# A closer page bound for the first gathers, and shorter waits on TensorE's counts for all gathers

## The edit

For the six gathers of the first token tile the bound on the pages that may hold their rows falls by five. The TensorE count that a gather waits for is now derived from the number of complete pairs: for gather 0 the front count goes from step 20 to step 15; for even gathers from 6 on it is one step lower than before, for odd ones from 7 on it is the same number. The last twelve keep their condition on TensorE.

```diff
@@ -512,14 +512,14 @@
             pool.sem_inc(s_scattered, 1)
             stored = 0
             for at in range(GATHERS):
-                pages = at + E
+                pages = at + E - (TOP_K - 1 if at < TOP_K else 0)
                 complete = min(-(-pages // 2), PAIRS)
                 for pair in range(stored, complete):
                     pool.wait_ge(s_store[pair % DEEP], 16 * (pair // DEEP + 1))
                 stored = complete
                 if at >= GATH_RING:
                     pool.wait_ge(s_acc, at - GATH_RING + 1)
-                ahead = at // 2 + 18 + SOON
+                ahead = complete + (2 if at < TOP_K else SOON + 1)
                 if at >= GATHERS - 2 * TOP_K:
                     pool.wait_ge(s_front_ps, fronts(at - GATHERS + 2 * TOP_K + PAIRS - 3 + LATE))
                 elif at % 2 == 0:
```

## What the kernel has to compute

```python
xn = _layernorm(x, axis=-1)
s = attention(xn, Wq, Wk, Wv, Wo)            # softmax over channels
logits = xn @ gate_weight.T; scores = softmax(logits)
# 3 of 8 groups of experts by their maximum, then 6 of 32 experts per row, weights renormalised
combine = zeros((T, E)).at[rows, topk_idx].add(topk_weight)
for e in range(32):
    h = silu(xn @ w1[e].T) * (xn @ w3[e].T)
    y = y + combine[:, e, None] * (h @ w2[e].T)
shared = silu(xn @ sw1.T) * (xn @ sw3.T) @ sw2.T
out = x + s * silu(y + shared)
```

## Where the time went without the edit

| | |
|---|---|
| median of 3 runs | 698.83 us (692.0 to 701.09) |
| the profiled execution's own time | 694.49 us |
| its span | 692.7 us |
| TensorE matmul busy | 560.1 us (81%) |
| VectorE busy | 469.8 us (68%) |
| GpSimd busy | 388.2 us (56%) |
| ScalarE busy | 359.3 us (52%) |
| mean granted TensorE clock | 0.919 |
| gathers (L529) | 192, 189.3 us busy, 946 ns median |

### One profiled run, no edit

The page is one execution under the profiler, slowest core; times in us unless marked ns, Lnnn a source line. Parts: engine busy times, 40 slices in busy tenths (PEclk is TensorE's granted clock), DMA queues, the critical chain, the costliest instruction groups (busy, mean ns, idle before and its releaser), DMA issues.

```text
span 692.7 us, 14447 instructions
## 1 busy us (share of the span) xinstructions
PE 560.1 (81%) x4095; PEld 442.5 (64%) x4095; DVE 469.8 (68%) x1443; ACT 359.3 (52%) x606; POOL 388.2 (56%) x402
## 2 busy tenths in 40 slices
PE   7779696987897979765999988888988888888830
PEld 6566575665675666544888777767766677677620
DVE  7969758876876867912443566776766667676685
ACT  5546354645573544522555555555655656555530
POOL 1256666667667766672003555655655656565654
PEclk9879888989798989976999999999999999999975
DMA  9996978788787865943887889889888888898764
GB/s 320 413 367 215 318 250 301 263 284 293 259 272 246 294 216 186 293 148 89 208 223 253 279 259 289 279 282 296 275 282 279 265 269 266 290 284 281 224 216 131
DMA packets 117912, 181.10 MB, mean 261 GB/s; under 512 B 25552, under 2 KB 75472, under 8 KB 116944
## 3 DMA queue, kind: packets, MB, share of 16 engines
q1 hardware_dynamic: 90736, 111.44, 48.3%
q0 software_dynamic: 18432, 50.36, 23.8%
q10 hardware_dynamic: 8672, 18.38, 7.8%
HBM read 81.56 MB, written 95.42 MB: 255 GB/s over the span
## 4 chain that ended last, share of the span: by engine, by line
PE 42%; DVE 24%; issue 12%; another core or an unknown queue 10%; ACT 9%; DMA 1%; ACTq 1%; DVEq 0%; POOL 0%
PE ps L860 18%; PE ps L882 7%; PE ps L843 5%; DVE sw L1171 3%; PE ps L734 3%; PE ps L750 3%; PE ps L870 3%; DVE w_all L1088 2%; PE ps L756 2%; ACT xnT L671 1%; ACT w_all L579 1%; DVE stats L915 1%; DVE work L1190 1%; PE ps L722 1%
## 5 line engine op out<-in xcount | busy, mean ns | idle before, releaser
L529 POOL DMA_INDIRECT early<-slots_d,slot_at x192 | 189.3, 986 | 177.9 <-PE ps L860 71.6
L505 POOL DMA_INDIRECT slots_d<-work,slot_at x168 | 171.6, 1022 | 108.6 <-issue 49.0
L860 PE MATMUL ps<-w_all,xnT 128*128 x798 | 108.6, 278 | 24.7 <-issue 17.9
L677 ACT ACTIVATE work<-ps 128x256 f32<-128x256 f32 x112 | 43.8, 391 | 114.9 <-remote 91.5
L860 PEld LDWEIGHTS ps<-w_all,xnT 128*128 128x128 f16 x798 | 69.8, 99 | 49.0 <-issue 37.1
L1195 DVE CAST work<-ps 128x256 f16<-128x256 f32 x75 | 31.7, 422 | 91.3 <-remote 68.2
L692 ACT ACTIVATE early<-ps 128x512 f32<-128x512 f32 x112 | 66.7, 597 | 46.9 <-remote 23.3
L1171 DVE SCALAR_TENSOR_TENSOR sw<-early,wk,sw 128x256 f32<-128x256 f32 x160 | 77.2, 482 | 6.0 <-DMA early<-slots_d,slot_at 2.6
L671 ACT ACTIVATE xnT<-ps 128x1024 f16<-128x1024 f16 x67 | 68.8, 1028 | 3.8 <-PE ps L843 3.8
L860 PE MATMUL ps<-w_all,sw 128*128 x396 | 53.0, 278 | 19.0 <-issue 17.8
L843 PE MATMUL ps<-ident,work 128*128 128x128 f16 x796 | 62.1, 220 | 5.9 <-issue 3.7
(11 more groups left out here) (164 smaller groups left out, 992.8 us busy)
## 6 DMA issues: line engine op xcount, KB each, us to landing
slots_d<-early SPq DMA_DIRECT2D x112, 256.0 KB
work<-slots_d SPq DMA_DIRECT2D x100, 256.0 KB
slots_d<-pad SPq DMA_DIRECT2D x7, 3072.0 KB
w_all<-in_wexp ACTq DMA_DIRECT2D x7, 1536.0 KB
slots_d<-work SPq DMA_DIRECT2D x1, 5120.0 KB, 19.8
s_all<-in_x SPq DMA_DIRECT2D x8, 512.0 KB, 5.3
ysh_d<-work ACTq DMA_DIRECT2D x8, 512.0 KB
early<-ysh_d SPq DMA_DIRECT2D x32, 128.0 KB
```

Source lines behind the costliest of these rows:

```text
L505: pool.indirect_dma_start(slots_d[:, :], bass.IndirectOffsetOnAxis(ap=slot_at[:, at:at + 1], axis=0), passing[:, t, :] if b < B - 1 else s ...
L529: pool.indirect_dma_start(gath[:, at % GATH_RING, :], None, slots_d[:, :], bass.IndirectOffsetOnAxis(ap=slot_at[:, rank_of(at):rank_of(at) ...
L860: mm = pe.matmul(ps[:, 5 + p % 2, h * 2 * I:(h + 1) * 2 * I], turned_x(p)[:, x_low * HC + k, h * P:(h + 1) * P], w16[:, bass.ds(at + (w_lo ...
```

## On the chip

New time over old: 1.014, so slower.

The changed kernel takes 709.71 us (median of 10 runs, 700.02 to 715.71), against 696.98 us for the kernel before on the same chip (10 runs, 691.78 to 701.21). The ratio is 1.014, 95% interval 1.0077 to 1.0203: slower by about 1.4%, less than 2%, but clear of noise, and above the range that was forecast. The profiled execution took 709.91 us, its span is 708.2 us.

A forecast was written before the change was run, and what follows sets the result against it. TensorE was taken to bound the expert stage, with GpSimd's waits off the path. The terms summed to 0 to -1 us against runs of 692.0 to 701.09 us: predicted 698 us, range 692 to 703.

The forecast's parts named there:

- TensorE bounds the stage: Expert stage, from about 371 us: TensorE busy 57.03 of 65 us and 71.02 of 80, GpSimd only 37.73 and 48.58.
- The first six gathers come about five steps earlier: Expert stage, GpSimd's first six gathers: moved earlier by five steps of 3.25 us, some 16 us at most.
- The even gathers from number 6 on move by less than a step: Expert stage, later gathers: even ones under one step (3.25 us) earlier, odd ones wait for the same TensorE count.
- GpSimd's waits (71.6 us for TensorE) are not on the path: Expert stage: these waits shrink or shift; the consumer, VectorE's sum, waited only 2.6 us for gathered data.
- sum 0 to -1 us: Whole kernel: 2.6 us is the most earlier gathers can give back, but those waits lie in the unmoved tail.
- The strongest way to slower: DMA queues, 0.89 busy: earlier gathers delay slot loads and stores, 0.15 us in 96 steps, about 14 us; given little chance.
- The tail does not move: Last twelve gathers: old condition kept, start at 668.36 us, go out one after another until 683.83 us.

## Looking back

### Why the prediction was wrong

The main cause: while GpSimd issues gathers one behind another, TensorE's counts reach the other engines late, and the change moved GpSimd's pauses so that some counts were held for 3 to 6 us at a time. A count that fell due in mid-run then kept VectorE and ScalarE waiting for the rest of the run and about a microsecond more, and TensorE after them. The changed kernel took 709.71 us, the kernel before 696.98 us. The clearest cases, from the end of the transposes to the first instruction that waits for their count:

| gathers in the run | kernel | left of the run, us | delay, us |
|---|---|---|---|
| none | before | | 0.04 |
| 2 | before | 0.48 | 1.09 |
| 4 | only the gathers from number 6 on changed | 2.91 | 3.86 |
| 6 | changed | 4.06 | 5.39 |
| 6, moving 16 numbers a row in place of 256 | changed otherwise | 4.03 | 5.51 |
| 7 | first tile's gathers held back and let go together | 4.10 | 5.85 |

In each of these with gathers the instruction started 0.6 to 1.8 us after the run's end. Not every count is held that long. In the kernel before, the recorded updates of the front count came a median of 0.01 us after TensorE's work ahead of the first gather (22 cases) and of 1.92 us where that work ended during a run (72 cases). Of these 72, 25 came with the run still going, at most 1.8 us late, nearly all for work that had ended in the run's first 1.3 us; the other 47 came 0.6 to 1.3 us after the run's end. Some updates are missing from the trace.

So the kernel before had late counts as well. Over pairs 24 to 69 the delays from TensorE's work to VectorE's cast of the same pair add up to 72 to 76 us in all eight kernels profiled, 74.9 before and 73.9 changed. What differs is how long a single one is, and the loop's length goes with that (one execution each; an eviction is ScalarE's copy of a pair's result, one a pair, and a delay includes what VectorE had still to do itself):

| kernel | delays over 3 us, pairs 16 to 69 | longest, us | first to last eviction, us |
|---|---|---|---|
| before | 0 | 2.19 | 348.4 |
| first six gathers earlier, two per step | 0 | 2.89 | 350.6 |
| all gathers one step earlier, each with its own count | 0 | 2.66 | 351.4 |
| only the first six changed | 2 | 4.85 | 355.1 |
| first six held back and let go together | 2 | 5.85 | 355.4 |
| only the gathers from number 6 on changed | 11 | 4.07 | 360.0 |
| changed | 14 | 5.79 | 360.4 |
| changed, narrow gathers | 10 | 5.51 | 365.1 |

Point by point:

- *TensorE bounds the stage.* Right: it was busy 57.03 of 65 us. But it is bound through its counts as well, and the shares of busy time don't show how much slack these have: delays of up to 2.19 us a pair stood in the fastest loop.
- *The first six gathers come about five steps earlier.* Half right: the first went at 366.85 instead of 371.02 us, 4.2 us earlier and not 16, since it had to wait for the store of a pair (7.0 us earlier if both are counted from the eviction of pair 0). By then the lowered counts had all been reached, so the six had nothing left to pause for and left in one run of 7.25 us. That this would happen could be read from the diff and the one wait of 53.4 us for a store. Changed alone, this part gave a ratio of 1.011; with these six earlier but at two per step it was 1.0046, and the loss between pairs 16 and 24 was gone (24.4 us, 24.8 before).
- *The even gathers from number 6 on move by less than a step.* True as arithmetic, but this hid what happened to the wait. Gather 8 waited for the front count of step 24 and now waits for that of step 23. Gather 7 waits for the first product of pair 26, which TensorE computes in step 23, behind that very front. So gather 8's wait is always met already, and from there on only every second gather can pause for TensorE. Changed alone, this part gave 1.0133. Coming earlier is not what cost: with all gathers one step earlier, each waiting for a fresh count, the ratio was 0.9973 (0.9929 to 1.0018).
- *GpSimd's waits (71.6 us for TensorE) are not on the path, since only VectorE's sum uses the gathers, so shrinking or moving them costs nothing; sum 0 to -1 us.* This is the step that failed: it put the effect of the gathers' timing on the other engines at nothing. The sums waited for gathered data as little as before (3.1 us, 2.6 before), but the waits, as pauses between gathers, decided when TensorE's counts came through. They did not even shrink (79.7 us behind transposes and first products, 74.4 before); they moved, and single delays grew from at most 2.19 to 5.79 us. The loop went from 24.8 to 31.5 us between pairs 16 and 24 and from 63.8 to 69.8 us between 24 and 44, and the time rose by 12.7 us.
- *The strongest way to slower, given little chance: the gathers' data crowd the DMA queues and cost 14 us.* About the right size for the wrong reason, which is luck. With each gather moving a sixteenth of the data the kernel was still 1.0183 times as slow as the one before.
- *The tail does not move.* Right: 23.4 us from the first of the last twelve gathers to the end, 24.3 before.

Part of the loss is the clock: after the first stall it was granted at 0.53 for 4 us, in which TensorE did 26 matmuls where it then did 44, about 1.6 us by an estimate from these two. The two halves of the change do not add up (1.011 and 1.0133 alone, 1.014 together), and their intervals are too wide to say by how much.

What stays open: by what path TensorE's counts are held up. It isn't the amount of data moved, though the narrow gathers still moved 128 rows each, so the number of transfers stays a candidate. And counts do come through inside a run, above all early in it. TensorE itself slowed after some products with none of its own waits visible, which would fit a queue of signals that fills up, but nothing here shows such a queue. That delays over 3 us stall the loop where as much lateness in smaller pieces does not is read from the two columns above and was not tried by itself. Nor is it shown why the long delays from the even gathers nearly end at about pair 70, though the gathers' waits stay as they are.

### What to carry to other kernels

A wait that looks idle on an engine off the path may still do work: here GpSimd's waits for TensorE broke up its runs of indirect DMAs. When moving or loosening such a wait, ask for each DMA whether it can still pause, that is, whether its wait is met already by the time the one ahead of it has gone, and keep runs short: a count that fell due 0.48 us before the end of a run of two was used 1.1 us late here, one that fell due 4.06 us before the end of a run of six 5.4 us late. To start gathers earlier, lower all their counts together rather than merging two into one (ratios 0.9973 and 1.0133 here).

### What was unexpected in the hardware

- TensorE's semaphore counts arrived late during unbroken runs of GpSimd's indirect DMAs, by 1.1 us in a run of two and by 5.4 us in one of six: roughly what was left of the run and 0.6 to 1.8 us more. Moving 16 numbers a row in place of 256 did not shorten it (5.5 us).
- In the kernel before, 25 of 72 counts that fell due during a run came through with the run still going, 0.01 to 1.8 us late, nearly all of them due in its first 1.3 us.
- During such a run TensorE ran on for some products and then slowed: eight transposes that take 0.61 us elsewhere came with gaps of 1.15 us after five of them and again after two more, with no wait of its own in the profile.
- An indirect DMA of 128 rows occupied GpSimd for 946 ns with 256 numbers a row and for 947 ns with 16.
